# Rounding q and k of both heads in a row, between two halves of the second head's exponentials

### Which function is being tuned?

```python
def attention_0(x, Wq, Wk, Wv, Wo, bo):      # x is the layernorm of the input, 16 heads of 64
    q, k, v = split_heads(x @ Wq), split_heads(x @ Wk), split_heads(x @ Wv)
    q, k = apply_rope(q), apply_rope(k)
    sim = einsum('bid,bjd->bij', q, k) * d ** -0.5
    sim = where(causal, sim, -inf)
    out = einsum('bij,bjd->bid', softmax(sim), v)
    return merge_heads(out) @ Wo + bo

x = x + attention_0(xn) * silu(ffn_0(xn))    # then a second layer: attention_1 and 8 experts
```

### What does the change do?

ScalarE's and VectorE's order in a pair changes; TensorE's, GpSimd's and SyncE's do not. ScalarE takes tiles 0 and 1 of the second head's exponentials, then the casts of q and k of both heads, then tile 2, the copy of the third v, tile 3, the copy of the fourth v. VectorE takes all four remainders behind the second head's maxima. Two waits of ScalarE on `stack_lo` go. In the last pair of a row there are no casts, but the order of exponentials and copies of v is the new one there as well.

```diff
             @block.scalar
             def _(act):
-                def exps(n, h):
-                    for i in range(NT):
+                def exps(n, h, tiles=range(NT)):
+                    for i in tiles:
...
                     own, other = HALF[h], HALF[1 - h]
                     act.wait_ge(qk_turned, 2 * n + 2)
-                    if h == 1:
-                        act.wait_ge(stack_lo, 4 * n + 1)
                     act.copy(qs[own, h, :], banks[own, 1, :]).then_inc(stack_hi, 1)
                     act.wait_ge(qk_turned, 2 * n + 3)
-                    if h == 1:
-                        act.wait_ge(stack_lo, 4 * n + 2)
                     act.copy(k1[own, h, :], banks[own, 2, :]).then_inc(stack_hi, 1)
...
                         for i in range(2):
                             take_v(*ahead, i, SLOT[i])
+                    exps(n, 1, range(2))
                     if turn:
-                        take_qk(n + 1, 0)
+                        for h in range(2):
+                            take_qk(n + 1, h)
+                    exps(n, 1, range(2, 3))
                     if slot == "project" or slot == "next_row":
                         take_v(*ahead, 2, SLOT[2])
-                    exps(n, 1)
-                    if turn:
-                        take_qk(n + 1, 1)
+                    exps(n, 1, range(3, NT))
                     if slot == "project" or slot == "next_row":
                         take_v(*ahead, 3, SLOT[3])
...
                     maxima(n, 1)
                     if turn:
-                        take_qk(n + 1, 0)
+                        for h in range(2):
+                            take_qk(n + 1, h)
                     if slot == "project" or slot == "next_row":
                         rope(ahead, 2, SLOT[2])
                     invert(n, 1)
-                    if turn:
-                        take_qk(n + 1, 1)
                     if slot == "project" or slot == "next_row":
                         rope(ahead, 3, SLOT[3])
```

### What does the profiler show before the change?

How to read it: one execution, slowest core, us unless ns; L and a number is a source line. 1 busy time by engine, 2 the same in 40 slices (tenths; PEclk the granted TensorE clock), 3 DMA queues, 4 the chain that set the end, 5 groups by cost and what they waited for, 6 DMA issues and landing times. The chain is left out here.

```text
span 2132.8 us, 39342 instructions
## 1 busy us (share of the span) xinstructions
PE 1951.3 (91%) x12160; PEld 1473.8 (69%) x12160; DVE 1439.5 (67%) x2908; ACT 1294.0 (61%) x3069; POOL 663.8 (31%) x1032
## 2 busy tenths in 40 slices
PE   1999999999999999999999779994899999999997
PEld 1877778778778777787787568884556556556653
DVE  5785785875867857858768553333677777777773
ACT  3664664665656656746656464541676776786774
POOL 0353443442543534425434313332101011011012
PEclk9999999999999999999999979997899999999999
DMA  6110211111102102111111183312000110011001
GB/s 218 41 41 23 49 41 32 41 31 41 41 22 51 41 22 51 41 32 41 31 31 41 46 327 119 104 64 81 20 21 1 50 49 22 27 49 49 0 30 40
DMA packets 72942, 111.82 MB, mean 52 GB/s; under 512 B 5952, under 2 KB 46784, under 8 KB 72256
## 3 DMA queue, kind: packets, MB, share of 16 engines
q1 hardware_dynamic: 72224, 108.62, 17.3%
q10 hardware_dynamic: 544, 1.05, 0.2%
HBM read 55.12 MB, written 20.97 MB: 36 GB/s over the span
## 5 line engine op out<-in xcount | busy, mean ns | idle before, releaser
L1522 DVE TENSOR_REDUCE nm<-ps 128x1 f32<-128x512 f32 x512 | 337.0, 687 | 115.2 <-PE ps L1381 111.2
L809 POOL TENSOR_SCALAR pr<-pr,rinv 128x128 f32<-128x128 f32 (+3 forms) x512 | 262.7, 532 | 398.2 <-DVE rinv L694 398.2
L1633 ACT ACTIVATE pt<-pst 128x512 f32<-128x512 f32 x512 | 296.1, 602 | 142.7 <-PE pst L1389 141.5
L570 ACT ACTIVATE pr<-sc,nmax 128x128 f32<-128x128 f32 (+3 forms) x512 | 263.6, 530 | 55.7 <-DVE nmax L683 55.6
L815 POOL TENSOR_TENSOR qk<-ra,rb 128x256 f32<-128x256 f32 x256 | 183.3, 737 | 243.5 <-DVE rb L705 186.1
L1381 PE MATMUL ps<-kb,qb 96*128 96x512 f32 x512 | 238.4, 468 | 12.7 <-DVE nm L1522 10.1
L683 DVE TENSOR_REDUCE nmax<-sc 128x1 f32<-128x128 f32 (+3 forms) x512 | 219.9, 484 | 34.3 <-PE sc L405 32.7
L417 PE MATMUL w<-ident,pr 128*128 128x128 f32 x1280 | 192.7, 285 | 37.5 <-DVE qs L712 26.6
L1389 PE MATMUL pst<-qb,kb 128*128 128x512 f32 x512 | 208.2, 408 | 6.6 <-ACT pt L1633 3.6
L403 PE MATMUL sc<-k,qs 128*128 128x256 f32 (+2 forms) x512 | 205.8, 403 | 0.0
L1381 PEld LDWEIGHTS ps<-kb,qb 96*128 96x128 f32 x512 | 98.0, 192 | 144.4 <-DVE nm L1522 95.7
(11 more groups left out here) (203 smaller groups left out, 4742.7 us busy)
## 6 DMA issues: line engine op xcount, KB each, us to landing
k<-k SPq DMA_DIRECT2D x256, 128.0 KB, 2.2
raw<-in_w SPq DMA_DIRECT2D x16, 704.0 KB, 5.6
raw<-in_w SPq DMA_DIRECT2D x8, 640.0 KB, 5.1
xa<-in_x SPq DMA_DIRECT2D x2, 2048.0 KB, 13.8
x<-in_x SPq DMA_DIRECT2D x8, 512.0 KB, 3.7
x_scratch<-x SPq DMA_DIRECT2D x8, 512.0 KB, 3.7
xt_hi_scratch<-xt_hi SPq DMA_DIRECT2D x1, 4096.0 KB, 13.3
xt_lo_scratch<-xt_lo SPq DMA_DIRECT2D x1, 4096.0 KB, 23.4
```

The costliest lines, as they stand in the source:

```text
L570: act.activation(pr[:, h, SOFF[i]:SOFF[i] + (i + 1) * P], sc[:, bank, at:at + (i + 1) * P], ACT.Exp, bias=nmax[:, h, i:i + 1], accum_out=r ...
L809: pool.tensor_scalar(p, p, rinv[:, h, i:i + 1], 1.0, ALU.mult, ALU.mult).then_inc(scaled, 1)
L1522: dve.tensor_reduce(nm[:, g % 2, i, h:h + 1], ps[:, i % 2, :], AXX, ALU.max, negate=True).then_inc(max_done, 1)
L1633: act.activation(pt[:, g % 2, h, i, :], pst[:, i % 2, :], ACT.Exp).then_inc(exp_done, 1)
```

### How fast was the old version?

| | |
|---|---|
| Time before, median of 3 runs | 2129.01 us (2128.57 to 2129.31) |
| The profiled execution: its own time | 2134.49 us |
| The profiled execution: span | 2132.8 us |
| TensorE busy over the span | 1951.3 us (91%) |
| VectorE busy | 1439.5 us (67%) |
| ScalarE busy | 1294.0 us (61%) |
| GpSimd busy | 663.8 us (31%) |
| From 58 to 1150 us, of 1092 us: TensorE, VectorE, ScalarE, GpSimd busy | 1043.16, 790.91, 658.20, 456.10 us |
| Granted TensorE clock from 58 to 1150 us | 0.99 |
| One exponential of the first attention (L570), mean | 0.530 us |
| One cast of q (L588), 64x512 | 0.580 us |

### What was predicted before the run?

The prediction took TensorE to bound the kernel where the change acts, in the first attention. Savings of 20 us (ordinary pairs), 10 (second-last), 5 (first) and 2 (last) made 37 us less: 2092 us, range 2078 to 2110 us.

### Faster or slower?

The edit saved 1.4% of the run time.

The changed kernel takes 2100.03 us, median of 4 runs (2099.39 to 2100.51), against 2129.16 us (2128.57 to 2129.33) for the kernel before on the same chip: a ratio of 0.9858 with a 95% interval of 0.9846 to 0.9871, so 29 us less. The forecast was 2092 us with a range of 2078 to 2110 us.

A forecast was written before the change was run, and what follows sets the result against it.

The forecast's parts named there:

- The step on ordinary pairs: 40 ordinary pairs of the first attention: ten transposes fall from 1.84 to 1.26 us, 0.58 us a pair, 20 us counted.
- The strongest way to a slower kernel: Third rope's 0.2 us slack fails if VectorE's remainders run 0.9 us later; about 2136 us; chance of slower 0.05.
- The step on the first pairs of a row: Eight first pairs, no weighting by V: wait of about 1.9 us becomes about 1.3 us on the rope, 5 us saved.
- The step on the second-last pairs: Eight second-last pairs of a row, waiting about 1.4 us, save some 1.2 us each, 10 us.
- The step on the last pairs: Last pair of a row: exponentials no longer behind a copy of v, perhaps 2 of 3.9 us behind GpSimd back.

### Why the time fell, and why by less than forecast

The kernel went from 2129.16 to 2100.03 us, 29 us less where 37 were forecast. The main cause is shown: TensorE's ten transposes of the first head's probabilities go into three PSUM banks, two of which hold the transposed q and k, so they wait for VectorE's third and fourth remainders (those of the second head's q and k), and these came too late in every pair that turns q and k. The 40 ordinary pairs got 0.53 us shorter each where the clock held, more than 20 us together. How late the fourth remainder is against TensorE decides an ordinary pair's length, whatever moved it. Each line is one kernel; the first figure is the end of the fourth remainder from the start of the ten transposes, read from an ordinary pair of its trace:

| kernel | fourth remainder ends | ordinary pair |
|---|---|---|
| before | 1.12 us after | 13.72 us |
| changed, with VectorE's order of before | 0.86 us after | 13.46 us |
| before, with two exponentials ahead of the first casts | 0.33 us after | 13.20 us |
| changed | 1.03 us ahead | 13.20 us |
| changed, casts ahead of all exponentials | 1.27 us ahead | 13.20 us |

From 1.12 to 0.86 us the pair gets shorter by the same 0.26 us, and it gets shorter by 0.26 us once more below that, so the moment of need lies about 0.6 us after the start. That fits the order of the ten: only the last four write the bank of k, and the weight loads of the first six take 0.65 us. At 0.33 us after the start or earlier there is nothing left to win. TensorE bounds the pair from there on.

**Rounding in a row is not what gains.** With only two exponentials moved into ScalarE's gap, and casts and remainders left as they were, the kernel took 2099.47 us, ratio 0.9848 (0.9832 to 0.9865), as good as the change (0.9858, 0.9846 to 0.9871). With the casts in a row and the gap left unfilled it took 2102.06 us (0.9861). Either half of the change on ScalarE brings the remainders in time, as long as VectorE takes its work in the order in which ScalarE delivers it. Only the mixture lost: ScalarE's new order with VectorE's old one took 2130.55 us (ratio 0.9996). Its ordinary pairs still won 0.26 us each, but in the second-last pairs VectorE stood 1.54 us before a reciprocal of exponentials that ScalarE does only after the casts, with the remainders behind it, and TensorE waited 2.10 us. These pairs took 12.55 us where the clock held (11.86 before), and in five of seven rows the granted clock fell behind the wait, which cost 1.2 to 1.5 us more in that pair and the next together.

**The step on ordinary pairs was right.** The forecast took 0.58 us a pair, because the ten transposes took 1.84 us and need 1.26, and counted 20 us for 40 pairs. In the 32 pairs that stand behind another ordinary one 0.53 us a pair came, 16.8 us; the eight right behind a row's first pair gave 5.6 us, part of it the clock. The first cast was placed 0.3 us later than before, the fourth remainder 1.0 us ahead of the transposes and the rope 0.2 us ahead; the trace has 0.26, 1.03 and 0.24 us. The strongest way to a slower kernel, that this slack of the rope fails, did not come about in these pairs.

**The step on the first pairs of a row: the gain came, the wait was mis-sized and the clock was left out.** These pairs have no weighting by V, so TensorE comes early to the transposes. The forecast had a wait of 1.9 us turn into one of 1.3 us on the rope, some 0.6 us a pair, 5 us saved. In the trace of the kernel before TensorE waits twice, 0.35 us for the rope and 1.90 us for the third remainder, with two transposes between them; in the changed kernel it waits 2.27 us at once, for a rope that stands behind all four remainders, and then does all ten transposes in a row. Where the granted clock held, the pair went from 12.60 to 12.01 or 12.10 us, so by 0.5 to 0.6 us, close to the forecast. The sum of the eight fell by only 2.2 us, because the clock fell to half in or right behind this pair in six rows of the first trace and in five of the second, at different moments; such a fall cost 1.1 us in the changed kernel (26.9 against 25.8 us for the first pair and the next together). The first two pairs of all rows took 219.2 us before and 211.4 after, 7.8 us saved against 9 forecast. The forecast had no term for the clock.

With the third rope ahead of the second head's remainders in the first pairs alone, the waits were 0.70 and 0.28 us, the kernel took 2094.07 us (0.9824, 0.9801 to 0.9847), and the clock fell in none of the eight rows of its trace. That is where the 6 us come from: where the clock held in the changed kernel too, the first two pairs took 25.85 us there and 25.83 us here, since the first was 0.8 us shorter and the next 0.75 us longer, behind VectorE's normalization of the next row. So the row of remainders costs these pairs little by itself; the cost lies in the clock, which fell behind the long wait that it leaves. This rests on one trace of each kernel, and the two intervals of the ratio just touch.

**The step on the second-last pairs was mis-sized.** This is the largest part of the miss. In the pair before the last of a row TensorE waited 1.41 us for the third remainder; the forecast took 1.2 us of it back each time, 10 us in all. 0.60 us each came in seven rows and 0.97 in the last, 5 us. TensorE's wait fell to 0.40 us, near what was forecast, but the next pair's scores then came up against another thing, which the forecast had at nothing: the copy of k between partitions. The timeline of the changed kernel there:

```profile
590.90 0.46 SPq L311 DMA_DIRECT2D k<-k  x1
...
591.65 1.38 PE L417 MATMUL w<-ident,pr 128*128 128x128 f32 x8 [0.40 <-DVE qs L709]
...
593.22 0.38 PE L403 MATMUL sc<-k,qs 128*128 128x256 f32 x1 [0.18 <-DMA k<-k]
```

The copy is issued at 590.90, when the first head's remainder of k is done, and takes 2.2 us in the median to land. The scores start at 593.22. The last four transposes start at 592.38 by the weight loads; in the kernel before the scores began 0.4 us behind them, here 0.84 us. When the casts, and with them the copy, went 0.3 us earlier (casts ahead of all exponentials), the pair took 10.90 us instead of 11.26. The Trainium skill, "DMA: Bandwidth & Descriptors", in its part on where a transfer's fixed time goes, puts a fixed cost of about 2.0 us on a DMA that GpSimd issues, most of it the receipt of the write; these copies are issued by SyncE, and their 2.2 us for 128 KB lie near it.

**The step on the last pairs was right.** The forecast had 2 us back because exponentials no longer stand behind the copy of the third v. The last pairs take 13.55 instead of 14.02 us, 3.3 us in seven rows: GpSimd's scaling now comes in time (TensorE's wait for it fell from 3.9 to 1.2 us).

**The removed waits show in the last pairs alone.** The change also took out ScalarE's two waits on the first head's remainders. With both put back the kernel took 2101.84 us (0.9854, 0.9837 to 0.9870), which the runs do not tell from the changed kernel, and ordinary pairs 13.20 us. But in its trace the last pairs take 14.05 us, as long as before: the exponentials of the pair ahead come later, and TensorE waits 0.33 us at the start of the last pair for GpSimd's scaling of them. So in the changed order the 3.3 us of the last pairs hang on the missing waits. With only two exponentials moved and the waits in place the last pairs took 13.54 us too, as there all exponentials stand ahead of the second head's casts. Without the waits ScalarE casts q of the second head (694.44 to 695.02) while VectorE still reads q of the first from the same bank (693.97 to 694.66), each on its own 64 partitions, and neither gets longer (0.58 and 0.69 us, as before). The Trainium skill, "PSUM — Partial Sum Buffer", under PSUM bank collisions, states that accesses of two engines to one bank run clean when they lie in different 32-partition quadrants; these durations agree.

**The rest of the miss.** Summed over the first attention the traces give 31.4 us of the 37. The ends of the rows took 1.6 us more in the changed kernel's trace, and 2 us of that are one row where the clock fell: TensorE had been idle for 1.92 us before its gate and up projections at 478.90, and the granted clock from 480 to 482 us was 0.50. The medians give 29.1 us; that the profiled execution of the kernel before took 5.3 us more than its median covers the difference.

### What carries over to other kernels?

Look for what releases the engine that sets the time, and how late it comes against the moment of need: shortening it beyond that moment gains nothing, and any reordering that reaches it, here a move of two exponentials into ScalarE's gap, gains all. When one engine's order changes, the engine that consumes from it must follow, or it stands before work that has moved back, with work that is ready behind it. Stages at the edge of a loop, which lack one piece of covering work, have other due times: work them out apart, with the next waits (a copy's landing, a rope, a normalization) beside the one that is removed. And look at the granted clock row by row before a trace's difference is put down to an order: here waits of the same length cost 1.1 us more in some rows than in others.

### What did the runs show of the hardware?

TensorE's granted clock fell after some waits of 1.9 to 2.3 us and not after others of the same length. Stretches of the changed kernel around the first pair of row 5 (window, us, then busy us and instructions of TensorE, its weight loads, VectorE, ScalarE and GpSimd, granted clock, DMA share, GB/s):

```profile
652.00:654.00 2.00, 2.00 (x14) 2.00 (x13) 1.59 (x3) 1.98 (x7) 1.43 (x2) 1.00 0.03 8
654.00:656.00 2.00, 0.39 (x3) 0.07 (x1) 1.91 (x4) 1.97 (x8) 0.00 (x0) 1.00 0.52 115
656.00:658.00 2.00, 1.33 (x6) 1.33 (x7) 2.00 (x7) 0.58 (x3) 1.09 (x3) 0.67 0.67 148
658.00:660.00 2.00, 2.00 (x11) 1.81 (x11) 1.90 (x3) 1.17 (x2) 2.00 (x4) 0.50 0.00 0
660.00:662.00 2.00, 2.00 (x16) 1.57 (x16) 1.71 (x5) 1.06 (x5) 0.49 (x1) 0.98 0.00 0
```

After 2.27 us of idleness the clock went from 1.00 to 0.50 (from 2.4 to 1.2 GHz) and came back around 660; at the lower level a score matmul of 256 columns takes 0.56 us instead of 0.36. In row 4 of the same trace the wait is 2.27 us too, and the clock stays at 1.00:

```profile
512.00:514.00 2.00, 0.06 (x1) 0.00 (x0) 1.91 (x5) 1.85 (x7) 0.00 (x0) 1.00 0.67 150
514.00:516.00 2.00, 1.66 (x15) 1.62 (x15) 2.00 (x6) 1.12 (x3) 1.43 (x4) 1.00 0.52 113
516.00:518.00 2.00, 2.00 (x17) 1.52 (x17) 2.00 (x5) 0.32 (x1) 2.00 (x3) 1.00 0.00 0
```

It fell in five of the eight rows (2, 3, 5, 6 and 7). The first pair with the rope earlier, two waits of 0.70 and 0.28 us, row 5:

```profile
650.50:652.50 2.00, 1.46 (x9) 0.99 (x10) 1.88 (x5) 2.00 (x7) 0.01 (x1) 1.00 0.72 159
652.50:654.50 2.00, 2.00 (x15) 1.36 (x13) 2.00 (x5) 0.78 (x2) 2.00 (x4) 1.00 0.30 66
```

The clock stays at 1.00, in this row and in the other seven. Two shorter waits are not safe either: with only the two exponentials moved, TensorE waits 0.71 and 0.74 us in the same pair, and the clock fell in three of eight rows, here in row 2:

```profile
224.00:226.00 2.00, 0.85 (x5) 0.29 (x3) 1.60 (x5) 1.98 (x6) 0.65 (x2) 1.00 0.52 115
226.00:228.00 2.00, 1.64 (x12) 1.31 (x12) 1.94 (x5) 1.41 (x4) 2.00 (x4) 0.89 0.37 82
228.00:230.00 2.00, 2.00 (x9) 1.60 (x9) 2.00 (x6) 0.30 (x1) 0.84 (x2) 0.50 0.30 66
```

What decides between the rows is not shown by these runs. The Trainium skill, "TensorE: Matmul & The Clock Gate", in Part 1, names these two levels and a return to the lower one after idleness; the rows agree on the levels and on idleness ahead of each fall.
